# Stores of a streaming row kernel issued from GpSimd instead of ScalarE

## What was changed

The store of a block is issued by GpSimd, after its two broadcasts at the start. GpSimd waits for the same count of scaled rows as ScalarE did, and it also waits at the end for the last stores. ScalarE keeps the loads of `alphas` and `bias` and the small additions. The transfers, their sizes, the slots and the waits of the loads are the same.

```diff
--- before.py
+++ after.py
@@ -81,6 +81,22 @@
             nc.gpsimd.partition_broadcast(bias_all[:].rearrange("p (k d) -> p k d", d=PIECE), staged[:, :, 1, :],
                                           channels=P).then_inc(bias_spread, 1)
 
+            def store(b, s):
+                pool.dma_start(out_blocks[b], x[s][:]).then_inc(x_stored[s], 16)
+
+            for s in range(SLOTS):
+                pool.wait_ge(scaled, (s + 1) * R)
+                store(s, s)
+            with pool.Fori(1, ROUNDS) as r:
+                for s in range(SLOTS):
+                    pool.wait_ge(scaled, r * (SLOTS * R) + (s + 1) * R)
+                    store(r * SLOTS + s, s)
+            for s in range(TAIL):
+                pool.wait_ge(scaled, (ROUNDS * SLOTS + s + 1) * R)
+                store(ROUNDS * SLOTS + s, s)
+            for s in range(SLOTS):
+                pool.wait_ge(x_stored[s], (ROUNDS + (1 if s < TAIL else 0)) * 16)
+
         @block.vector
         def _(dve):
             def take_dot(s, j, before):
@@ -126,28 +142,21 @@
             def add_one(k):
                 nc.scalar.activation(gain[:, k:k + 1], dot[:, k:k + 1], ACT.Copy, bias=1.0).then_inc(gain_ready, 1)
 
-            def store(b, s):
-                act.dma_start(out_blocks[b], x[s][:]).then_inc(x_stored[s], 16)
-
             act.dma_start(staged[:, :, 0, :], alphas_dram).then_inc(alphas_staged, 16)
             act.dma_start(staged[:, :, 1, :], bias_dram).then_inc(bias_staged, 16)
 
-            def rows(b, first, s):
+            def rows(first, s):
                 for j in range(R):
                     act.wait_ge(dot_done, first + j + 1)
                     add_one(s * R + j)
-                act.wait_ge(scaled, first + R)
-                store(b, s)
 
             for s in range(SLOTS):
-                rows(s, s * R, s)
+                rows(s * R, s)
             with act.Fori(1, ROUNDS) as r:
                 for s in range(SLOTS):
-                    rows(r * SLOTS + s, r * (SLOTS * R) + s * R, s)
+                    rows(r * (SLOTS * R) + s * R, s)
             for s in range(TAIL):
-                rows(ROUNDS * SLOTS + s, (ROUNDS * SLOTS + s) * R, s)
-            for s in range(SLOTS):
-                act.wait_ge(x_stored[s], (ROUNDS + (1 if s < TAIL else 0)) * 16)
+                rows((ROUNDS * SLOTS + s) * R, s)
 
 
 def kernel(**inputs):
```

## The computation

```python
xa = X @ alphas                 # X: (16384, 4096) f32, alphas: (4096,)
y = X * xa[:, None] + bias + X  # bias: (4096,)
```

## Baseline

| What | Value |
|---|---|
| median of three runs | 1247.5 us (1247.17 to 1247.94) |
| profiled execution, its own time | 1247.54 us |
| span of the profile | 1245.7 us |
| VectorE busy | 1135.5 us (91%) |
| ScalarE busy | 27.2 us (2%) |
| GpSimd busy | 8.6 us (1%) |
| bytes moved, mean rate | 536.93 MB, 431 GB/s |

### Its profile

One profiled execution on the slowest core, in us unless ns is written; L12 is line 12 of the kernel. 1 busy time (PEld: TensorE's weight loads), 2 busy tenths in 40 slices (PEclk: granted clock), 3 DMA queues, 4 the chain that ended last, 5 costly groups with the idle time before them and its releaser, 6 DMA issues.

```text
span 1245.7 us, 1278 instructions
## 1 busy us (share of the span) xinstructions
DVE 1135.5 (91%) x384; ACT 27.2 (2%) x129; POOL 8.6 (1%) x6
## 2 busy tenths in 40 slices
DVE  5999999999898898988989889898898988989984
ACT  0000000000000000000000000000000000000000
POOL 2000000000000000000000000000000000000000
DMA  9999999999999999999999999999999999999998
GB/s 403 421 437 427 435 434 437 426 436 436 435 428 435 436 431 432 434 437 429 434 434 437 426 437 435 437 426 436 436 432 430 435 436 429 435 432 438 430 435 388
DMA packets 18498, 536.93 MB, mean 431 GB/s; under 512 B 2080, under 2 KB 2112, under 8 KB 2112
## 3 DMA queue, kind: packets, MB, share of 16 engines
q1 hardware_dynamic: 9216, 268.44, 50.0%
q10 hardware_dynamic: 9280, 268.47, 49.9%
HBM read 268.47 MB, written 268.44 MB: 431 GB/s over the span
## 4 chain that ended last, share of the span: by engine, by line
another core or an unknown queue 51%; DMA 20%; DVE 15%; issue 11%; SPq 1%; DVEq 0%; ACTq 0%
DMA out_y<-x 12%; DVE products L90 9%; DMA x<-in_r_X 8%; DVE x L97 6%; SPq L60 1%; DVEq L27 0%; SPq L67 0%; DVEq L88 0%; DVEq L116 0%; ACTq L130 0%
## 5 line engine op out<-in xcount | busy, mean ns | idle before, releaser
L90 DVE SCALAR_TENSOR_TENSOR products<-x,alphas_all 128x4096 f32<-128x4096 f32 x128 | 570.1, 4454 | 93.5 <-DMA x<-in_r_X 91.3
L97 DVE SCALAR_TENSOR_TENSOR x<-x,gain,bias_all 128x4096 f32<-128x4096 f32 x128 | 568.1, 4480 | 0.0
L127 ACT ACTIVATE gain<-dot 128x1 f32<-128x1 f32 x128 | 26.0, 203 | 1191.3 <-DVE products L90 1191.3
L90 DVE DVE_READ_ACCUMULATOR products<-x,alphas_all 128x1 f32 x128 | 18.1, 141 | 0.0
L78 POOL PARTITION_BROADCAST alphas_all<-x x1 | 4.3, 4294 | 7.9 <-DMA x<-in_L_rec_alphas 7.9
L81 POOL PARTITION_BROADCAST bias_all<-x x1 | 4.3, 4297 | 0.0
L127 ACT ACT_TABLE_LOAD x1 | 1.3, 1283 | 2.0 <-issue 2.0
L159 POOL MEMSET const-bfloat16-1.0<- 128x1 bf16 x1 | 0.1, 101 | 0.0
L159 POOL MEMSET const-uint8-127<- 128x1 uint8 x1 | 0.1, 101 | 0.0
L159 POOL MEMSET const-float32-0.0<- 128x1 f32 x1 | 0.1, 98 | 0.2 <-issue 0.2
L159 POOL MEMSET const-float32-1.0<- 128x1 f32 x1 | 0.1, 98 | 0.0
## 6 DMA issues: line engine op xcount, KB each, us to landing
x<-in_r_X SPq DMA_DIRECT2D x64, 4096.0 KB, 28.1
out_y<-x ACTq DMA_DIRECT2D x64, 4096.0 KB, 50.2
x<-in_L_rec_alphas ACTq DMA_DIRECT2D x1, 16.0 KB, 7.5
x<-in_L_rec_bias ACTq DMA_DIRECT2D x1, 16.0 KB, 9.9
```

Of the source, the lines that this page charges most:

```text
L90: nc.vector.scalar_tensor_tensor(products[:], x[s][:, j * D:(j + 1) * D], 1.0, alphas_all[:], ALU.mult, ALU.mult, accum_out=dot[:, k:k + 1 ...
L97: nc.vector.scalar_tensor_tensor(row, row, gain[:, k:k + 1], bias_all[:], ALU.mult, ALU.add).then_inc(scaled, 1)
L127: nc.scalar.activation(gain[:, k:k + 1], dot[:, k:k + 1], ACT.Copy, bias=1.0).then_inc(gain_ready, 1)
```

## Forecast, written ahead of the run

The prediction took the DMA transfers to bound the kernel: 1247.5 us plus 1 us for a later issue of the last store gave 1248.5 us, forecast as 1249 us, with a range of 1241 to 1266 us.

## Timing with the edit

The kernel needs nearly the same time, 0.45% more.

The median went from 1247.61 us to 1253.45 us (six runs each, 1247.02 to 1248.83 before and 1252.66 to 1253.68 after): 5.8 us slower, a ratio of 1.0045 with a 95% interval of 1.0032 to 1.0058. The profiled execution after has a span of 1251.8 us, 6.1 us above the span before.

What follows compares the result with a forecast made beforehand.

Steps and rivals of the forecast that it cites:

- the transfers set the time: Middle of the run: 16 DMA engines busy throughout at 433 GB/s, while VectorE has 275.05 us of work in 300 us.
- moving the whole stream of stores does not change their rate: Middle: the store's issue can move to another engine without changing what DMA engines carry; little room for a better rate.
- the rival: Store packets through GpSimd's queue: each costs 0.03 us more, adding 17 us, 1265 us; no chance of its own given.
- the slower side: Whole kernel: slower by over 0.2%, chance 0.38.
- a later issue of the last store: End of the kernel, where the last store follows the last scaled row: 1 us added, counted once.
- the likeliest case: Whole kernel: time within 0.2% of before, chance 0.42.

## Afterwards

### Why the prediction was right on the stream and wrong on the end

**The main cause.** The change made the kernel 5.8 us slower (1247.61 to 1253.45 us) because GpSimd now closes last. At the end of its part of the kernel each engine runs a DRAIN instruction, its closing drain, before it meets the others. With the change GpSimd waits for the last store to land and only then drains, and that drain took 5.290 us when 64 transfers had been issued from GpSimd; ScalarE, which closed last before, drained in 0.008 us. Nothing else runs in that time: no transfer moves and no engine computes. With 63 of the 64 stores issued from GpSimd, and only the last store and the closing waits (those for the last stores to land) put on ScalarE, so that the drain ran under the last store, the kernel took 1247.96 us, no different from before (ratio 0.9995, 0.9983 to 1.0007).

**Right: the transfers set the time, and moving the whole stream of stores does not change their rate.** The middle moves 433 GB/s before and after, with the DMA engines busy throughout. The Trainium skill says in "DMA: Bandwidth & Descriptors", section "Issuing engines are not separate DMA queues", that transfers interleave on the same 16 DMA engines, whichever engine started them. The trace of this change agrees: the queue of the loads and the queue of the stores each take half of the 16 engines' time (49.8% and 49.7%), and the rate is 433 GB/s both times. This holds for stores that all go through one queue: with 38 of them issued from ScalarE and 26 from GpSimd the rate in the middle fell to 420 GB/s and the kernel took 1300.93 us.

**Right: the rival did not happen.** The prediction's strongest case on the slower side was that packets from GpSimd's queue would each cost 0.03 us more, which would have given 1265 us. A store packet took 0.497 x 16 x 1251.8 / 9216 = 1.08 us. The 1.07 us that the prediction gives for the kernel before counts 64 packets of the loads of `alphas` and `bias` among its 9280; over the 9216 of the stores it is 1.08 us too. The rate in the middle did not fall, and the run with 63 stores from GpSimd was not slower.

**Wrong: what the end costs.** The prediction said that the move counts once, at the end, and put 1 us there for a later issue of the last store, which gave 1248.5 us in the sum, 1249 us as the forecast, and no measurable change as the likeliest case. The place was right and the term was not. The later issue is smaller than that: in the two traces GpSimd starts to issue the last store 0.30 us after the last scaled row is done, where ScalarE started 0.04 us after it. With the last store alone issued from GpSimd the kernel took 1247.77 us against 1247.66 us, a difference within the noise (the interval reaches to 1.1 us). The step that failed is that the end was priced by the issue of the last store alone: what the engine that closes last does after the landing was put at nothing, and there the drain took 5.290 us. 1253.45 us lies within the predicted range of 1241 to 1266 us, but that is luck as far as the mechanism goes: the range was that wide because of slower packets, which did not come. The slower side, on which the 0.45% lies, had a chance of 0.38.

**Why the drain is long.** It takes 0.041 us when GpSimd waits last but has issued nothing, 0.130 us after one 16 KB load over 1200 us earlier, 0.135 us after one 4 MB store just before the end, 2.187 us after 26 stores and 5.290 us after 64, each read from one profiled execution. That is about 0.08 to 0.09 us for each transfer issued, 0.082 us over the 64, by number and not by size. What the engine does in that time no run shows.

**How much of it can be hidden.** With all stores on GpSimd, and only the closing waits moved to ScalarE, the drain started under the last store and ended 2.7 us after its landing, and the kernel took 1250.39 us (ratio 1.0018 to the kernel before, 0.9998 to 1.0038). Before that run 1248.4 us had been expected, with the whole drain hidden; by the trace half of it stayed. With the last store also on ScalarE the drain ended 2.6 us after the landing of GpSimd's last store, and before the kernel's last landing. So in both runs a part of the drain followed the last landing of GpSimd's own transfers; why, and why that part is 2.6 to 2.7 us, was not settled.

**Where the trace before could have told it.** It could not tell the price: GpSimd had issued nothing, and its 5.5 us drain at 11.3 us was the second broadcast still running. It did show which engine closed last (ScalarE, at 1245.5 us, with a drain of 8 ns), and the diff shows that the closing waits moved along with the stores. That was the question to ask.

### What to carry to other kernels

When the issue of transfers moves to another engine, look at which engine does the closing waits, since its drain then stands bare behind the last landing. Where GpSimd issues many transfers, price its closing drain by their number (0.082 us each here) and let its last transfer land some 3 us before the kernel's last one (the drain ended 2.6 us after its landing with 63 transfers), with the closing waits on another engine. Move only the end to the other engine: a split of the stores between two engines all along took 4.0% longer here. When the middle of two traces is the same, compare the time from the last landing to the end before anything else.

### What the runs showed that was not expected

- GpSimd's closing drain grows with the number of transfers issued from it: 0.041, 0.130 to 0.135, 2.187 and 5.290 us for 0, 1, 26 and 64.
- A drain that starts while GpSimd's transfers are in flight ends 2.6 to 2.7 us after the last of them has landed, and not at once.
- With the stores split between ScalarE's queue (38) and GpSimd's (26) the kernel took 1300.93 us, 4.0% more, though all 64 through either queue moved at 433 GB/s in the middle. A load then took 56.1 us to land instead of 28.1 in the kernel before, and a store about 25 us instead of 50.2. The Trainium skill's page "DMA: Bandwidth & Descriptors", section "Queues, rings and completion order", says that each DMA engine takes the queues that hold work in turn; the longer landing of loads beside two store queues agrees with that, but no run here isolates it.
